# Reading out the chosen candidates' rows: one compare-multiply-sum instruction each in place of three wide passes

**Trace summary.** The page is one execution under the profiler, slowest core; times in us unless marked ns, Lnnn a source line. Parts: engine busy times, 40 slices in busy tenths (PEclk is TensorE's granted clock), DMA queues, the critical chain, the costliest instruction groups (busy, mean ns, idle before and its releaser), DMA issues.

```text
span 11316.5 us, 209784 instructions
## 1 busy us (share of the span) xinstructions
PE 9366.4 (83%) x63844; PEld 8031.6 (71%) x63844; DVE 8665.1 (77%) x42277; ACT 6116.9 (54%) x19221; POOL 8041.4 (71%) x8259
## 2 busy tenths in 40 slices
PE   6778888888888888888888888888888888888764
PEld 4667777777777777777777777777777777777643
DVE  4555668788887888878787888878788887878667
ACT  2444555555565555555555555555555555555432
POOL 4777777777777777777777777777777777777500
PEclk7888999999999999999999999999999999999865
DMA  2333333333333333333333333333333333333200
GB/s 71 108 105 108 110 107 107 108 108 106 108 108 107 108 108 109 107 107 108 107 108 108 109 107 108 108 106 107 108 109 106 107 108 108 108 105 105 74 2 2
DMA packets 441888, 1136.72 MB, mean 100 GB/s; under 512 B 134864, under 2 KB 162000, under 8 KB 440656
## 3 DMA queue, kind: packets, MB, share of 16 engines
q0 software_dynamic: 393216, 1074.27, 33.0%
q1 hardware_dynamic: 47568, 49.04, 1.5%
HBM read 1118.57 MB, written 4.19 MB: 99 GB/s over the span
## 4 chain that ended last, share of the span: by engine, by line
POOL 63%; issue 21%; PE 8%; ACT 5%; DVE 3%; POOLq 0%; DMA 0%; SPq 0%; DVEq 0%; ACTq 0%
POOL G L371 63%; PE bank L461 2%; ACT dg L601 2%; PE bank L463 2%; PE bank L537 1%; PE bank L391 1%; ACT prT L596 1%; PE bank L450 1%; ACT pr L592 1%; DVE hh L918 1%; ACT sg L631 1%; PE bank L543 0%; DVE h L842 0%; DVE h L799 0%; ACT hT L662 0%
## 5 line engine op out<-in xcount | busy, mean ns | idle before, releaser
L371 POOL DMA_INDIRECT G<-in_table,row x8192 | 8033.9, 981 | 2615.6 <-issue 2614.4
L461 PE MATMUL bank<-dg,G 128*128 128x128 f32 x16384 | 3498.4, 298 | 677.6 <-issue 541.9
L463 PE MATMUL bank<-G,dg 128*128 128x128 f32 x16384 | 3434.9, 294 | 0.0
L461 PEld LDWEIGHTS bank<-dg,G 128*128 128x128 f32 x16384 | 2778.7, 213 | 823.2 <-issue 665.4
L463 PEld LDWEIGHTS bank<-G,dg 128*128 128x128 f32 x16384 | 2763.0, 212 | 0.0
L601 ACT ACTIVATE dg<-ident,wt 128x128 f32<-128x128 f32 x8192 | 2497.5, 399 | 0.0
L596 ACT ACTIVATE prT<-bank 128x512 f32<-128x512 f32 (+3 forms) x1536 | 780.1, 539 | 1524.1 <-PE bank L391 1523.7
L440 PE MATMUL bank<-kT,qz 128*128 128x512 f32 x2048 | 1098.0, 619 | 48.0 <-ACT qz L587 42.7
L450 PE MATMUL bank<-vv,prT 128*128 128x16 f32 x8192 | 1034.9, 267 | 52.9 <-ACT prT L596 52.9
L450 PEld LDWEIGHTS bank<-vv,prT 128*128 128x128 f32 x8192 | 1000.7, 199 | 102.6 <-ACT prT L596 81.3
L799 DVE SCALAR_TENSOR_TENSOR h<-sg,hh 128x512 f32<-128x512 f32 x464 | 321.8, 693 | 902.4 <-ACT sg L631 898.9
(11 more groups left out here) (155 smaller groups left out, 15490.5 us busy)
## 6 DMA issues: line engine op xcount, KB each, us to landing
G<-in_table,row POOLq DMA_INDIRECT x8192
adjA<-in_adj SPq DMA_DIRECT2D x64, 256.0 KB, 2.9
adjB<-in_adj SPq DMA_DIRECT2D x64, 256.0 KB
xin<-in_x SPq DMA_DIRECT2D x16, 256.0 KB, 3.0
x<-in_x SPq DMA_DIRECT2D x16, 256.0 KB, 3.4
out_y<-xo SPq DMA_DIRECT2D x16, 256.0 KB, 2.5
wcq<-in_wcq SPq DMA_DIRECT2D x1, 512.0 KB, 5.7
wco<-in_wco SPq DMA_DIRECT2D x1, 512.0 KB, 6.5
```

The costliest lines, as they stand in the source:

```text
L371: gp.indirect_dma_start(out=G[i][:, j, :], out_offset=None, in_=a["table"][:, :], in_offset=bass.IndirectOffsetOnAxis(ap=row[i][:, j:j + 1 ...
L461: pe.matmul(psK, G[i][:, j, 0:D], dg[:, j, :], start=j == 0, stop=j == TOPK - 1, skip_group_check=True)
L463: last = pe.matmul(psV, dg[:, j, :], G[i][:, j, D:2 * D], start=False, stop=j == TOPK - 1, skip_group_check=True)
```

**Timings so far.**

- time before: 11331.09 us (11329.15 to 11333.28)
- the profiled execution's own time: 11318.28 us, span 11316.5 us
- TensorE busy: 9366.4 us (83%)
- VectorE busy: 8665.1 us (77%), 42277 instructions
- ScalarE busy: 6116.9 us (54%)
- GpSimd busy: 8041.4 us (71%), 8192 fetches of 981 ns in the mean
- chain that ended last: GpSimd 63%, issue 21%, TensorE 8%, ScalarE 5%, VectorE 3%
- first and last fetch issued: at 131.8 us and 10660.6 us

**Computes.**

```python
def _pk(x, Wq_pk, pk_keys):
    q = (x @ Wq_pk).reshape(b, n, P, HEADS, DIM_KEY).transpose(2, 0, 1, 3, 4)
    sim = jnp.einsum('pbnhd,pkhd->pbnhk', q, pk_keys)
    scores, idx = jax.lax.top_k(sim, PK_TOPK)                 # 16 of 128, twice
    index = (idx[0][..., :, None] + idx[1][..., None, :] * NUM_KEYS).reshape(b, n, HEADS, 256)
    score = (scores[0][..., :, None] + scores[1][..., None, :]).reshape(b, n, HEADS, 256)
    final_scores, pk_idx = jax.lax.top_k(score, FINAL_TOPK)   # 16
    final_indices = jnp.take_along_axis(index, pk_idx, axis=-1)
    return (jax.nn.softmax(final_scores, axis=-1), final_indices)

k = jnp.einsum('bnhk,bnhkd->bnhd', kv_scores, keys_table[ind])
v = jnp.einsum('bnhk,bnhkd->bnhd', kv_scores, values_table[ind])
```

**Patch.** Before, one pass compared the 16 positions with 0 to 53 (`hit`, 16 x 54 = 864 elements), a second multiplied the hits by `candi`, and a third summed each group of 54 into `rowf`. After, the positions are copied to float32, and for each of the 16 one instruction compares `iota` with that position, multiplies by `candi`, and gives the sum as a second output. The sixteen stand where the second pass stood, ahead of the line that writes `hh`; the third pass stood behind that line.

```diff
-        pos = sb("pos", [P, TOPK], u32)
+        pos, posf = sb("pos", [P, TOPK], u32), sb("posf", [P, TOPK])
...
                 if T is not None:
                     need(b)
-                    b = put(dve.tensor_tensor(hit[:], pos[:].rearrange("p (j c) -> p j c", c=1).to_broadcast([P, TOPK, NC]),
-                                              iota[:].rearrange("p (j c) -> p j c", j=1).to_broadcast([P, TOPK, NC]), ALU.is_equal))
+                    b = put(dve.tensor_copy(posf[:], pos[:]))
                 for g in range(2):
                     if stage[g] is not None:
...
                 if T is not None:
                     need(b)
-                    b = put(dve.tensor_tensor(hit[:], hit[:], candi[:].rearrange("p (j c) -> p j c", j=1)
-                                              .to_broadcast([P, TOPK, NC]), ALU.mult))
+                    for j in range(TOPK):
+
+                        b = put(dve.scalar_tensor_tensor(out=hit[:, j, :], in0=iota[:], scalar=posf[:, j:j + 1], in1=candi[:],
+                                                         op0=ALU.is_equal, op1=ALU.mult, accum_out=rowf[:, j:j + 1]))
                 if F is not None:
                     dve.wait_ge(y_ready, steps(dve, p, like, F))
                     need(nw[0])
...
                 if T is not None:
                     i = (n - LT) % GBUF
-                    need(b)
-                    b = put(dve.tensor_reduce(rowf[:], hit[:], AX, ALU.add))
                     dve.wait_ge(ew_ready, v)
                     b2 = put(dve.reciprocal(trec[:], tsum[:]))
```

**Estimate beforehand.** GpSimd's indirect row fetches were taken to bound the kernel. VectorE's loss would mostly vanish in its waits, the gathers keep their pace and start 1 to 3 us later, giving 11335 us, range 11312 to 11520.

**Outcome.** The edit saved 1.4% of the run time.

The changed kernel takes 11176.40 us (11174.79 to 11177.66) against 11330.12 us of the kernel before in the same comparison: ratio 0.9864, 95% interval 0.9847 to 0.9882. The prediction was 11335 us, no difference. The two profiled executions span 11316.5 and 11174.1 us, 142.4 us apart.

What follows compares the result with a forecast made beforehand.

Steps and rivals of the forecast that it cites:

- The gathers keep their pace: GpSimd's indirect row fetches in the steady stretch: about 20.6 us a slot, unchanged; only their start moves.
- slack: VectorE's wait for ScalarE's tanh in the steady stretch: 591.2 us in 6000 us, 2.0 us a slot.
- VectorE's loss: VectorE per slot: three passes of 3.13 us go, sixteen instructions of 3.6 us, a copy and reads come; 0.6 to 3 us lost.
- a loss of 3.4 us: VectorE per slot if each accumulating instruction with its read takes 0.4 us: about 1 us beyond slack, about 11800 us.
- The accumulated sums are read out by instructions of their own: On VectorE, if sums need separate reads: 16 overlapped reads may add one to three us a slot.
- The added work vanished in VectorE's waits: Up to about 2 us a slot of VectorE's delay vanishes in its wait for the tanh.
- 2.5 us later at equal cost: `hh` on VectorE: the last pass now stands ahead of the four L918 instructions, so `hh` is ready some 2.5 us later.
- the 1 to 3 us foreseen: Start of GpSimd's gathers: moves by 1 to 3 us, while their pace stays.
- The rival named: VectorE loses 3.4 us a slot, more than its slack, over 512 slots: about 11800 us; chance of slower 0.32.

**Why the prediction was wrong.**

**What set the time.** The kernel became 1.36% faster (ratio 0.9864, interval 0.9847 to 0.9882) because GpSimd's indirect fetches are no longer held up by VectorE's compare pass. GpSimd issues 8192 of them one after the other, and they set the pace from 132 us to the last of them. A fetch that began between 0.02 and 0.85 us into the 1.04 us compare pass, which reads two SBUF tensors, ended 0.82 us after that pass, however early in it it had begun: it took up to 1.84 us instead of 0.947. Over the run that was 139 us. The sixteen short instructions that replaced the passes also read two SBUF tensors, but stretch the fetches by 15 us in all. The fetches' busy time fell by 143.0 us and the span by 142.4 us.

**What shows that it is the operands.** With the old three passes kept, and only one input of the compare pass and one of the multiply pass moved to PSUM, the kernel took 11152.17 us, ratio 0.9853 (0.9836 to 0.9869): the same gain with the same passes, equally long, in the same order. With one input of the compare pass alone moved, nothing was gained (ratio 0.9993, 0.9983 to 1.0003), since now the multiply pass held the fetches up, by 143.5 us instead of 7.6. Before, a fetch held up by the compare pass had put the next one at the multiply pass's end, in one slot 0.93 us into its 1.05 us. With a 1 us pass added to the changed kernel as extra work, it took 11281.37 us with both inputs in SBUF and 11163.09 us with one of them in PSUM. The Trainium skill's "SBUF — State Buffer", section "Who interferes with whom", says that a VectorE instruction with two SBUF inputs contends with a GpSimd instruction that reads SBUF, since its second input comes through the read interface that they share; the trace agrees, with 1.79 us for a fetch within such a pass and 0.95 us with one input in PSUM. The same section of the Trainium skill tells of a probe in which a `tensor_tensor`, the operation of the compare and the multiply pass, did not stall a DMA; here it held up the indirect fetches, 1.79 us instead of 0.95, and the measurement decides. That it is the fetch's reading of its row numbers from SBUF that waits is not shown.

**The step that failed: "The gathers keep their pace".** The prediction saw rightly that the fetches bound the kernel, and that VectorE had slack. From this it concluded that nothing VectorE gains could shorten the end, and put the change's effect on a fetch's duration at nothing. It took the fetch's duration, 981 ns in the mean, as GpSimd's own. It was not: the median was 947 ns and the longest 1841 ns, so the mean held 34 ns x 8192 = 279 us of something else, and the timeline of the kernel before had fetches of 1.17 and 0.99 us beside the wide passes:

```profile
5606.17 1.04 DVE L899 TENSOR_TENSOR hit<-pos,iota 128x864 f32<-128x864 uint32 x1
...
5606.86 1.17 POOL L371 DMA_INDIRECT G<-in_table,row  x1 [0.30 <-issue]
...
5607.46 1.05 DVE L912 TENSOR_TENSOR hit<-hit,candi 128x864 f32<-128x864 f32 x1
5608.34 0.99 POOL L371 DMA_INDIRECT G<-in_table,row  x1 [0.30 <-issue]
```

Both end 0.82 us after the pass in which they began. VectorE acted on the bottleneck without any semaphore between the two, so the chain of waits, which follows semaphores, showed only GpSimd.

**The size of VectorE's loss.** The prediction put 0.6 to 3 us a slot on the sixteen instructions and their reads; it was 0.4. Their pairs came every 0.197 us, 3.15 us for sixteen, and a copy took 0.14 us, where the three passes had taken 2.88 us from start to start; VectorE's busy time between 3000 and 9000 us rose from 16.8 to 17.1 us a slot. An instruction of 54 elements was estimated at 225 ns from its recorded neighbours, and the passes at their recorded 3.13 us; recorded times overlap, and what counts is the distance of the starts. VectorE's wait for the tanh shrank from 2.0 to 1.6 us a slot, so the loss stayed inside its slack. Two of the sums were also off: 3.6 us for the sixteen, with the copy and reads of up to 3 us, makes the loss up to 3.6 us and not 3, and a loss of 3.4 us is 1.4 us beyond a slack of 2.0, which in 512 slots would have made about 12050 us and not 11800.

**What held, and what did not.** The accumulated sums are read out by instructions of their own. The added work vanished in VectorE's waits. That `hh`, the feed-forward layer's input to `h1`, would be ready 2.5 us later at equal cost was misread: only the third pass, 1.04 us, moved ahead of it. Its first write came 3.58 us after the slot's compare or copy instead of 2.21 us (medians), 1.4 us later, and GpSimd still waited for nothing but its own issue. The first fetch began 0.5 us later (132.3 against 131.8 us), less than the 1 to 3 us foreseen. The rival named, a slower VectorE beyond its slack, did not come about; a faster fetch was not among what was named.

**What to carry to other kernels.**

When an engine that sets the pace runs thousands of equal instructions, compare their mean with their median and maximum before taking the duration as fixed, and look in the timeline at what another engine runs beside the long ones. In this kernel long VectorE instructions with two SBUF inputs were paid for in the indirect fetches that GpSimd issued: one input of each in PSUM, or many short instructions, took 1.4% off without less work on VectorE. When one such instruction is defused, look at the next one in line, which may only have been shielded by the first.

**What the runs showed of the hardware that was not expected.**

The hold-up goes with the end of the instruction. Behind the compare pass every stretched fetch ended 0.81 to 0.84 us after the pass's recorded end, wherever in it the fetch had begun; behind the 0.68 us feed-forward instruction that multiplies into `h1` it was 0.85 us in the median. A fetch begun before the compare pass was not stretched by it, not even one begun 7 ns before.

Sixteen short instructions cost far less than one long one. The 1207 fetches that fell among the sixteen lost 15.1 us / 1207 = 13 ns each on average, though these run 3.15 us a slot; the 303 that fell into the compare pass lost 139.4 us / 303 = 460 ns each. Whether that is their length or the accumulator reads between them was not tried.

Two SBUF inputs are not the only case. The instructions that make the attention masks read one SBUF tensor, 512 elements from float32 to bf16, and in the kernel before 55 fetches lost 7.3 us beside them, up to 0.25 us each. What sets them apart from other instructions with one input was not tried.

In the changed kernel two instructions with 512 elements and two SBUF inputs, those that compute `h1`, still stretch fetches by 69.5 and 35.4 us. Whether that time can be saved as well was not tried.
